# Sums of routed experts loaded, added and stored chunk by chunk, with four shared units ahead of the expert slots and four behind

## The chip, the core and the metric

The kernel runs on one core of a Trainium2 chip. The metric is the device time of one execution in microseconds (us). The engines are TensorE (PE, with its weight loads as PEld), VectorE (DVE), ScalarE (ACT), GpSimd (POOL) and SyncE (SP, which here only issues DMAs); the core has 16 DMA engines.

## What is computed

The input x is 64 sequences of 64 tokens, 128 wide: 4096 tokens. A gated cross-attention block adds to x, then a gated mixture of experts does. Only the second block matters here:

```python
gates = jax.nn.sigmoid(xf @ Wg)                     # 8 experts
vals, idx = jax.lax.top_k(gates, TOP_K)             # TOP_K = 2
vals = vals / vals.sum(axis=-1, keepdims=True)
w = jnp.zeros((T, E), x.dtype).at[jnp.arange(T)[:, None], idx].add(vals)
shared = jax.nn.silu(xf @ Ws1) * (xf @ Ws3) @ Ws2   # every token
h = jax.nn.silu(jnp.einsum('td,edf->tef', xf, We1)) * jnp.einsum('td,edf->tef', xf, We3)
routed = jnp.einsum('tef,efd,te->td', h, We2, w)    # two experts of each token
out = (shared + routed) / (N_SHARED + TOP_K)
...
x = x + jnp.tanh(g_ffn[0]) * out                    # xf is the layer-normed x, T = 4096 tokens, hidden width 256
```

So each token gets one shared-expert row and two routed rows, the latter with a weight each.

## The kernel before

**Stages.** The first 228 us or so are attention and routing, 32 tiles of 128 tokens. Then comes a row of *units* (`UNITS` of them). A *shared* unit applies the shared expert to one chunk of 512 tokens (`CT`; there are `NC` = 8 chunks). A *slot* unit applies one routed expert to rows gathered for it: 27 slots (`SLOTS`), s = 0 to 26, of 512 rows (12 of them) or 256 rows (15 of them). Slots 0 to 6 hold the first 256 rows of experts 0 to 6, slots 7 to 25 hold what is left of all experts, and slot 26 the first rows of expert 7. `AHEAD` = 5 shared units come first, then all slots, then the other 3 shared units.

**One unit on the engines.** PE transposes the gathered rows of a slot (`turn_rows`, L1449), multiplies up (`up`, L1409 to L1411), multiplies down (`down`, L1435 to L1437), and transposes the result of the unit before (`turn_sums`, L1460). ACT takes the transposed rows (`high_rows`, L887), the silu (`silu`, L874), the high half of the hidden values (`high`, L881) and the result of down (`take_sums`, L894). DVE forms the low halves (`low_rows`, L1208; L1190), the product (L1183), and takes each unit's sums (`add_sums`): for a shared unit it adds them into `x_sb` (L1219), for a slot it copies them to a buffer (L1224), and POOL then stores them by indirect DMA to each token's row in DRAM, `token_sums` (`scatter_sums`, L763). Each engine runs its own program in the order of the code; semaphores join them.

**What the slots wait for.** POOL writes the normed rows of all tiles to `expert_rows` in DRAM by 64 indirect DMAs (`scatter`, L683). SP loads the rows of a slot from there (`load_rows`, L553): those of slots 0 to 6 once the first 24 tiles have landed, or all of them if the expert's share asks for it; those of slots 7 to 25 only once all 64 DMAs have landed.

**Buffers.** The transposed rows of a slot go into chunk s % `XT` of `xT_hi` and `xT_lo`, whose chunks 0 to `XT` - 1 belong to finished shared units; chunks `XT` to `AHEAD` - 1 hold a fourth set of expert weights. `got2` is `xT_lo` again, `got1` is `c_sb`, which held the gathered rows.

**The end.** Every token has two routed rows, the lower one in the first half of `token_sums`, the higher one in the second. SP loads the 8 chunks of lower rows into `got1`, then the 8 chunks of higher rows into `got2` (`load_sums`, L589). ACT scales the lower rows by the token's weight (`scale_sums`, L919, 32 instructions). DVE (`combine`) adds the lower rows of all chunks (L1248, 8 instructions), then scales and adds the higher rows of all chunks (L1254, 32 instructions), and SP stores each finished chunk (L604).

Of the kernel before, what the change touches and what calls it, by code (L numbers as in the profile page):

```python
# [5 lines left out]
ALU = mybir.AluOpType  # L6
# [6 lines left out]
P = 128  # L13
# [16 lines left out]
def gated_attention_and_experts(nc, x, ctx_in, g_xattn, g_ffn, ln1_g, ln1_b, ln2_g, ln2_b,  # L30
# [11 lines left out]
    CH = 4  # L42
    NC = NT // CH
    CT = CH * P
# [7 lines left out]
    T = B * L  # L52
# [16 lines left out]
    XALL = -(-XROWS // (P * ZROWS)) * P * ZROWS  # L69
    WBUF = 4  # L70
    OWN = 3
    XT = 3
    YBUF = 4
    RING = 6
    XBUF = 4
    SHARED = NC
    AHEAD = 5
    EARLY = 3
    LB = 4
    MVS = 4 * LB  # L80
    UNITS = SHARED + SLOTS
# [16 lines left out]
    ys = nc.dram_tensor("token_sums", (YROWS, D), F32).ap()  # L98

    with ExitStack() as stack:  # L100
# [7 lines left out]
        x_sb = sb("x_sb", [P, NT, D])  # L108
# [46 lines left out]
        top2 = sb("top2", [P, NT])  # L155
# [53 lines left out]
        got1 = c_sb[:, :, :].rearrange("p t d -> p (t d)")[:, 0:NT * D].rearrange("p (t d) -> p t d", d=D)  # L209
        got2 = xT_lo[:, :, :].bitcast(F32).rearrange("p c (k d) -> p (c k) d", d=D)  # L210
# [78 lines left out]
        g_ready = sem("g_ready")  # L289
# [25 lines left out]
        y_taken = sem("y_taken")  # L315
        ys_stored = [sem(f"ys{i}_stored") for i in range(YBUF)]
        second_found = sem("second_found")
        scaled = sem("scaled")
        shares_ready = sem("shares_ready")
        got_lower = [sem(f"got_lower{c}") for c in range(NC)]  # L320
        got_higher = [sem(f"got_higher{c}") for c in range(NC)]
        lower_added = sem("lower_added")
# [50 lines left out]
        def unit_of_chunk(c):  # L373

            return c if c < AHEAD else c + SLOTS

# [127 lines left out]
        def _(sp):  # L504
# [77 lines left out]
                if found_of(s) is not None and found_of(s) + WBUF < DYN:  # L582
                    load_weights(found_of(s) + WBUF)

            def load_sums(to, at, landed):
                for c in range(NC):
                    if to is got2 and c >= AHEAD:
                        sp.wait_ge(g_ready, FIRST_PIECE[unit_of_chunk(c) + 1])
                    sp.dma_start(to[:, c * CH:(c + 1) * CH, :].rearrange("p t d -> p (t d)"),  # L589
                                 ys[at + c * CT:at + (c + 1) * CT, :].rearrange("(p r) d -> p (r d)", p=P)).then_inc(  # L590
                                     landed[c], 16)

            sp.wait_ge(rows_lo, SLOTS)
            for m in range(YBUF):
                sp.wait_ge(ys_stored[m], all_stores(m, 1))
            load_sums(got1, 0, got_lower)
            sp.wait_ge(y_ready, unit_of(SLOTS))
            for m in range(YBUF):
                sp.wait_ge(ys_stored[m], all_stores(m))
            load_sums(got2, T, got_higher)  # L600
            for c in range(NC):
                o = slice(c * CH, (c + 1) * CH)
                sp.wait_ge(result_ready, c + 1)
# [179 lines left out]
        def _(act):  # L783
# [92 lines left out]
            def high(n):  # L876
                for q in pieces_of(n):
                    act.wait_ge(h_done, q + 1)
                    if q >= 4:
                        act.wait_ge(y_ready, UNIT_OF[q - 4] + 1)  # L880
                    act.activation(h_hi[:, q % 4, :], h[:, q % 2, :], ACT.Copy).then_inc(h_hi_done, 1)  # L881
# [7 lines left out]
            def take_sums(n):  # L889
                act.wait_ge(y_ready, n + 1)  # L890
                if n >= 2:
                    act.wait_ge(y_turned, n - 1)
                w = columns(n)
                act.activation(yT[:, n % 2, 0:w], ps[:, 4 + n % 2, 0:w], ACT.Copy).then_inc(yT_ready, 1)  # L894
# [5 lines left out]
            def unit(n):  # L900
                if n == TAIL_UNIT:
                    gate_exponentials(NG - 1)
                turned, raised = turned_in(n), raised_in(n)
                for slot in turned:
                    high_rows(slot)
                for one in raised:
                    silu(one)
                for one in raised:
                    high(one)
                take_sums(n)  # L910

            def scale_sums():

                for c in range(NC):
                    act.wait_ge(got_lower[c], 16)
                    if c == 0:
                        act.wait_ge(shares_ready, 1)
                    for i in range(c * CH, (c + 1) * CH):
                        last = act.activation(got1[:, i, :], got1[:, i, :], ACT.Copy, scale=top1[:, i:i + 1])  # L919
                    last.then_inc(scaled, 1)  # L920

            attention_steps(step, first)
            expert_units(unit)
            scale_sums()

        @block.vector
        def _(dve):
# [298 lines left out]
            def unit(n):  # L1226
# [13 lines left out]

                hidden(raised_in(n), sums)

            def combine():
                dve.wait_ge(y_taken, UNITS)
                for c in range(NC):
                    dve.wait_ge(scaled, c + 1)
                    o = slice(c * CH, (c + 1) * CH)
                    dve.tensor_tensor(x_sb[:, o, :], x_sb[:, o, :], got1[:, o, :], ALU.add).then_inc(lower_added, 1)  # L1248
                dve.wait_ge(shares_ready, 1)
                for c in range(NC):  # L1250
                    dve.wait_ge(lower_added, c + 1)
                    dve.wait_ge(got_higher[c], 16)
                    for i in range(c * CH, (c + 1) * CH):
                        last = dve.scalar_tensor_tensor(out=x_sb[:, i, :], in0=got2[:, i, :], scalar=top2[:, i:i + 1],  # L1254
                                                        in1=x_sb[:, i, :], op0=ALU.mult, op1=ALU.add)
                    last.then_inc(result_ready, 1)

            for i in range(0, LB, 2):
                first_stats([i, i + 1])
                first_aggregates([i, i + 1])  # L1260
            attention_steps(step, lambda: hidden([0], lambda: None))
            expert_units(unit)
            add_sums(UNITS - 1)
            combine()

        @block.tensor
# [252 lines left out]
```

## Time and profile before

| | |
|---|---|
| runs, median of 3 | 403.06 us (399.54 to 404.37) |
| profiled execution | 403.95 us |
| its span, first to last instruction | 402.2 us |
| busy PE / PEld / DVE | 333.4 / 260.1 / 323.7 us |
| busy ACT / POOL | 249.6 / 264.7 us |

The rows further down come from the profiled execution; their times count from the start of its span. Busy shares are averages over stages that differ; the change touches the stretch from about 240 us on.

### The profile page before, as it was taken

Reading aid. Unit: us, or ns where it says so; the run is one execution under the profiler, and the core shown is the slowest. Engines: PE = TensorE matmul, PEld = TensorE weight load, DVE = VectorE, ACT = ScalarE, POOL = GpSimd, SP = SyncE. Lnnn points to the kernel's source line nnn. Section 1 sums busy time; section 2 is a strip of 40 time slices with the busy share of each in tenths; the row PEclk is TensorE's granted clock in tenths of the full one; section 3 lists DMA queues with packets and bytes.
Section 4 is the critical chain, followed back from the end, with each engine's and each line's share of the span. In section 5 each row is a group of like instructions: output and inputs, shape, how many; then the busy total and the mean of one; then the engine's idle time right before and its main releaser. Section 6 shows DMA issues by size and latency. Waiting matters only on the chain.

```text
span 402.2 us, 10850 instructions
## 1 busy us (share of the span) xinstructions
PE 333.4 (83%) x3758; PEld 260.1 (65%) x3758; DVE 323.7 (80%) x864; ACT 249.6 (62%) x592; POOL 264.7 (66%) x372
## 2 busy tenths in 40 slices
PE   0599999999979999899985687998999999888800
PEld 0266667666747777677765465897888888777600
DVE  3378999889998999999998297898677777765667
ACT  1256788888865877567755433666666666555680
POOL 3384686768745798688775876776477777777200
PEclk9999999999997999699998596999999999999965
DMA  3969299991100000001010113855677766741747
GB/s 85 296 200 402 76 383 389 398 358 45 42 2 2 17 28 28 17 23 35 23 33 19 45 52 86 310 168 159 191 248 264 243 237 235 273 172 51 255 183 209
DMA packets 40468, 63.13 MB, mean 157 GB/s; under 512 B 5888, under 2 KB 25216, under 8 KB 40416
## 3 DMA queue, kind: packets, MB, share of 16 engines
q1 hardware_dynamic: 34288, 52.81, 38.0%
q0 software_dynamic: 4544, 9.38, 7.1%
q8 instruction: 30, 0.49, 0.5%
q10 hardware_dynamic: 1584, 0.27, 0.4%
q14 instruction: 22, 0.18, 0.1%
HBM read 17.39 MB, written 30.11 MB: 118 GB/s over the span
## 4 chain that ended last, share of the span: by engine, by line
PE 50%; POOL 12%; DVE 12%; issue 12%; ACT 10%; DMA 3%; DVEq 0%; SPq 0%; ACTq 0%; POOLq 0%
POOL expert_rows L683 9%; PE ps L1350 6%; PE ps L1409 5%; PE ps L1411 5%; PE ps L1410 5%; PE ps L1301 4%; PE ps L1339 3%; PE ps L1369 2%; ACT c_sb L919 2%; PE ps L1360 2%; PE ps L1437 2%; PE ps L1436 2%; PE ps L1435 2%; DVE row_max L1117 2%; PE ps L1460 2%
## 5 line engine op out<-in xcount | busy, mean ns | idle before, releaser
L683 POOL DMA_INDIRECT expert_rows<-c_sb,pos x64 | 64.9, 1014 | 18.8 <-issue 16.6
L1183 DVE TENSOR_TENSOR prob<-ps,probT 128x512 f32<-128x512 f32 x55 | 37.5, 690 | 26.8 <-ACT probT L874 13.2
L874 ACT ACTIVATE probT<-ps 128x512 f32<-128x512 f32 x55 | 32.6, 599 | 32.6 <-PE ps L1411 25.4
L725 POOL TENSOR_TENSOR k_mask<-k_st,head_mask 128x512 f32<-128x512 f32 x32 | 33.6, 1049 | 27.8 <-ACT k_st L838 27.6
L1117 DVE TENSOR_REDUCE row_max<-ps 128x16 f32<-128x1024 f32 x32 | 39.1, 1222 | 13.4 <-PE ps L1301 13.1
L1301 PE MATMUL ps<-k_mask,qT 32*64 32x256 f32 x512 | 44.7, 420 | 5.3 <-DVE prob L1123 4.5
L763 POOL DMA_INDIRECT token_sums<-probT,y_at x38 | 38.0, 1000 | 16.4 <-issue 10.4
L763 POOL DMA_INDIRECT token_sums<-prob,y_at x40 | 40.1, 1002 | 13.3 <-issue 11.3
L881 ACT ACTIVATE h_hi<-prob 128x512 fp32r<-128x512 f32 x55 | 34.4, 629 | 21.4 <-DVE prob L1183 21.4
L846 ACT ACTIVATE probT<-ps 128x512 f32<-128x512 f32 x64 | 35.1, 595 | 9.1 <-PE ps L1350 9.0
L1123 DVE TENSOR_TENSOR prob<-ps,row_max 128x1024 f32<-128x1024 f32 x32 | 39.2, 1224 | 1.1
L1190 DVE TENSOR_TENSOR h_lo<-prob,h_hi 128x512 fp32r<-128x512 f32 x55 | 36.1, 690 | 3.6 <-ACT h_hi L881 3.3
L808 ACT ACTIVATE prob<-prob 128x1024 f32<-128x1024 f32 x32 | 33.8, 1057 | 6.5 <-DVE prob L1123 6.4
L1350 PE MATMUL ps<-ident,prob 128*128 128x128 f32 x256 | 35.9, 287 | 0.0
L1350 PEld LDWEIGHTS ps<-ident,prob 128*128 128x128 f32 x256 | 31.5, 150 | 0.0
L1160 DVE RECIPROCAL inv_sum<-ps 128x128 f32<-128x128 f32 x32 | 30.3, 946 | 0.7 <-PE ps L1386 0.7
L1409 PE MATMUL ps<-xT_hi,w_hi 128*128 128x512 f32 (+1 forms) x64 | 24.5, 383 | 5.4 <-DVE prob L1183 4.1
L737 POOL TENSOR_TENSOR xT_lo<-xT_f,xT_hi 128x128 fp32r<-128x128 f32 x32 | 15.1, 471 | 18.4 <-ACT xT_f L861 18.4
L1409 PE MATMUL ps<-xT_hi,wbuf_hi 128*128 128x512 f32 (+1 forms) x60 | 21.9, 365 | 2.2 <-issue 2.2
L1301 PEld LDWEIGHTS ps<-k_mask,qT 32*64 32x64 f32 x512 | 13.9, 136 | 14.7 <-issue 9.9
L1411 PE MATMUL ps<-xT_hi,w_lo 128*128 128x512 f32 (+1 forms) x64 | 23.2, 363 | 0.0
L1410 PE MATMUL ps<-xT_lo,w_hi 128*128 128x512 f32 (+1 forms) x64 | 23.2, 362 | 0.0
(207 smaller groups left out, 971.5 us busy)
## 6 DMA issues: line engine op xcount, KB each, us to landing
expert_rows<-zeros SPq DMA_DIRECT2D x35, 520.0 KB, 5.6
wbuf_hi<-w_hi SPq DMA_DIRECT2D x15, 384.0 KB, 2.7
wbuf_lo<-w_lo SPq DMA_DIRECT2D x15, 384.0 KB, 3.3
c_sb<-expert_rows SPq DMA_DIRECT2D x12, 260.0 KB, 2.9
w_raw<-in_L_ffn_We_dram SPq DMA_DIRECT2D x24, 128.0 KB, 4.6
c_sb<-token_sums SPq DMA_DIRECT2D x8, 256.0 KB, 4.3
xT_lo<-token_sums SPq DMA_DIRECT2D x8, 256.0 KB, 5.1
out_dram<-x_sb SPq DMA_DIRECT2D x8, 256.0 KB, 2.4
```

Source lines behind the costliest of these rows:

```text
L683: pool.indirect_dma_start(out=xs, out_offset=bass.IndirectOffsetOnAxis(pos[:, k, i:i + 1], 0), in_=c_sb[:, i, :], in_offset=None).then_inc ...
L763: pool.indirect_dma_start(out=ys, out_offset=bass.IndirectOffsetOnAxis(y_at[:, s, k:k + 1], 0), in_=yrows(s)[:, k * D:(k + 1) * D], in_off ...
L846: act.activation(probT[:, m, pairs, :].rearrange("p h q -> p (h q)"), p_pT[:, half, :], ACT.Copy).then_inc(probT_done, 1)
L1117: dve.tensor_reduce(row_max[:, b, :], p_s, AX_X, ALU.max).then_inc(max_done, 1)
L1123: dve.tensor_tensor(prob[:, b, :, :], p_s, row_max[:, b, :].unsqueeze(2).broadcast_to([P, HEADS, L]), ALU.subtract).then_inc(s_shifted, 1)
L1183: dve.tensor_tensor(h[:, q % 2, :], ps[:, up_bank(q, 1), :], act_g[:, q % 2, :], ALU.mult).then_inc(h_done, 1)
L1190: dve.tensor_tensor(h_lo[:, q % 4, :], h[:, q % 2, :], h_hi[:, q % 4, :].bitcast(F32), ALU.subtract).then_inc(low_done, 1)
L1301: last = pe.matmul(ps[o, 2 + g, HG * L * part:HG * L * (part + 1)], qT[c, b, o], k_mask[c, b, s, :, :].rearrange("p h k -> p (h k)"), star ...
L1350: last = pe.transpose(ps[:, 4 + half, (hp % 4) * P:(hp % 4 + 1) * P], flat[:, hp * P:(hp + 1) * P], ident[:, :])
L1409: pe.matmul(o, w_up(n, False, which, f), xT_hi[:, c, 0:w], start=True, stop=False)
L1410: pe.matmul(o, w_up(n, False, which, f), xT_lo[:, c, 0:w], start=False, stop=False)
L1411: last = pe.matmul(o, w_up(n, True, which, f), xT_hi[:, c, 0:w], start=False, stop=True)
```

## The change

`AHEAD` goes from 5 to 4, so that the shared unit of chunk 4 stands behind the slots, and `XT` from 3 to 2, so that slot rows alternate between two chunks instead of three (the fourth set of weights moves to chunks 2 and 3). At the end, SP loads three chunks of lower rows, then alternates higher and lower ones; ACT scales four chunks of lower rows ahead of the last unit's `take_sums`; DVE alternates between adding a chunk of lower rows and a chunk of higher rows, and takes the last unit's sums two chunks before the end of that.

```diff
-    XT = 3
+    XT = 2
...
-    AHEAD = 5
+    AHEAD = 4
     EARLY = 3
+    LOWER_FIRST = 3
+    SCALED_FIRST = 4
...
-            load_sums(got1, 0, got_lower)
+            for c in range(LOWER_FIRST):
+                load_sums(got1, c)
             sp.wait_ge(y_ready, unit_of(SLOTS))
             for m in range(YBUF):
                 sp.wait_ge(ys_stored[m], all_stores(m))
-            load_sums(got2, T, got_higher)
+            for c in range(NC):
+                if c >= AHEAD:
+                    sp.wait_ge(g_ready, FIRST_PIECE[unit_of_chunk(c) + 1])
+                load_sums(got2, c)
+                if c + LOWER_FIRST < NC:
+                    load_sums(got1, c + LOWER_FIRST)
...
                 for one in raised:
                     high(one)
+                if n == UNITS - 1:
+                    scale_sums(range(SCALED_FIRST))
                 take_sums(n)
...
-            scale_sums()
+            scale_sums(range(SCALED_FIRST, NC))
...
+            def add_lower(c):
+
+                dve.wait_ge(scaled, c + 1)
+                dve.wait_ge(y_taken, unit_of_chunk(c) + 1)
+                o = slice(c * CH, (c + 1) * CH)
+                dve.tensor_tensor(x_sb[:, o, :], x_sb[:, o, :], got1[:, o, :], ALU.add).then_inc(lower_added, 1)
+
+            def add_higher(c):
+
+                if c == 0:
+                    dve.wait_ge(shares_ready, 1)
+                dve.wait_ge(lower_added, c + 1)
+                dve.wait_ge(got_higher[c], 16)
+                for i in range(c * CH, (c + 1) * CH):
+                    last = dve.scalar_tensor_tensor(out=x_sb[:, i, :], in0=got2[:, i, :], scalar=top2[:, i:i + 1],
+                                                    in1=x_sb[:, i, :], op0=ALU.mult, op1=ALU.add)
+                last.then_inc(result_ready, 1)
...
             def combine():
...
+                add_lower(0)
+                for c in range(NC - 1):
+                    if c == NC - 2:
+                        add_sums(UNITS - 1)
+                    add_lower(c + 1)
+                    add_higher(c)
+                add_higher(NC - 1)
...
             expert_units(unit)
-            add_sums(UNITS - 1)
             combine()
```

PE, where the second shared unit ends and the fourth begins (L1435 to L1437 are `down` of the second, L1409 and L1410 the start of `up` of the fourth). Before:

```order
L1435 MATMUL ps<-h_hi,w_hi 128x512 [waits low_done]
L1436 MATMUL ps<-h_hi,w_lo 128x512
L1437 MATMUL ps<-h_lo,w_hi 128x512
L1409 MATMUL ps<-xT_hi,w_hi 128x512 [waits h_done,xT_lo_ready]
L1410 MATMUL ps<-xT_lo,w_hi 128x512
```

The same place after (21 lines further down in the code: L1456 to L1458 are `down`, L1470 `turn_rows`, L1430 `up`):

```order
L1456 MATMUL ps<-h_hi,w_hi 128x512 [waits low_done]
L1457 MATMUL ps<-h_hi,w_lo 128x512
L1458 MATMUL ps<-h_lo,w_hi 128x512
L1470 MATMUL ps<-ident,c_sb 128x128 [waits slots_ready,xrows0_in]
L1470 MATMUL ps<-ident,c_sb 128x128
L1430 MATMUL ps<-xT_hi,w_hi 128x512 [waits h_done,xT_lo_ready]
```

The transposes of slot 0, with their wait for its rows, now stand ahead of the up matmuls of the fourth shared unit; before they stood ahead of those of the fifth.

DVE, from the add of the last-but-one shared unit on. Before (L1219 adds a shared unit's sums, L1248 adds lower rows, L1254 higher rows; the rows that go on to chunk 7 are left out):

```order
L1219 SCALAR_TENSOR_TENSOR x_sb<-ps,gate,x_sb 128x512 [waits y_turned] x2
L1248 TENSOR_TENSOR x_sb<-x_sb,c_sb 128x512 [waits scaled,y_taken]
L1248 TENSOR_TENSOR x_sb<-x_sb,c_sb 128x512 [waits scaled] x7
L1254 SCALAR_TENSOR_TENSOR x_sb<-xT_lo,top,x_sb 128x128 [waits got_higher0,lower_added,shares_ready]
L1254 SCALAR_TENSOR_TENSOR x_sb<-xT_lo,top,x_sb 128x128 x3
L1254 SCALAR_TENSOR_TENSOR x_sb<-xT_lo,top,x_sb 128x128 [waits got_higher1,lower_added]
```

After (L1228, L1257 and L1266 are the same three), the start:

```order
L1228 SCALAR_TENSOR_TENSOR x_sb<-ps,gate,x_sb 128x512 [waits y_turned]
L1257 TENSOR_TENSOR x_sb<-x_sb,c_sb 128x512 [waits y_taken,scaled] x2
L1266 SCALAR_TENSOR_TENSOR x_sb<-xT_lo,top,x_sb 128x128 [waits got_higher0,lower_added,shares_ready]
L1266 SCALAR_TENSOR_TENSOR x_sb<-xT_lo,top,x_sb 128x128 x3
L1257 TENSOR_TENSOR x_sb<-x_sb,c_sb 128x512 [waits y_taken,scaled]
L1266 SCALAR_TENSOR_TENSOR x_sb<-xT_lo,top,x_sb 128x128 [waits got_higher1,lower_added]
```

and the end:

```order
L1228 SCALAR_TENSOR_TENSOR x_sb<-ps,gate,x_sb 128x512 [waits y_turned]
L1257 TENSOR_TENSOR x_sb<-x_sb,c_sb 128x512 [waits y_taken,scaled]
L1266 SCALAR_TENSOR_TENSOR x_sb<-xT_lo,top,x_sb 128x128 [waits got_higher6,lower_added]
L1266 SCALAR_TENSOR_TENSOR x_sb<-xT_lo,top,x_sb 128x128 x3
L1266 SCALAR_TENSOR_TENSOR x_sb<-xT_lo,top,x_sb 128x128 [waits got_higher7,lower_added]
```

The higher rows of a chunk now follow one chunk behind its lower rows, and the sums of the last unit have moved behind the higher rows of chunk 5.

ACT, the end of its units. Before (L894 is `take_sums`, here of the last two units, L919 `scale_sums`):

```order
L894 ACTIVATE k_mask<-ps 128x512 [waits y_turned,y_ready] x2
L919 ACTIVATE c_sb<-c_sb,top 128x128 [waits shares_ready,got_lower0]
L919 ACTIVATE c_sb<-c_sb,top 128x128 x3
L919 ACTIVATE c_sb<-c_sb,top 128x128 [waits got_lower1]
L919 ACTIVATE c_sb<-c_sb,top 128x128 x3
```

After (L901 is `take_sums`, L928 `scale_sums`; of the first four chunks the first and the last are shown as they end and begin):

```order
L901 ACTIVATE k_mask<-ps 128x512 [waits y_turned,y_ready]
L928 ACTIVATE c_sb<-c_sb,top 128x128 [waits shares_ready,got_lower0]
...
L928 ACTIVATE c_sb<-c_sb,top 128x128 [waits got_lower3]
L928 ACTIVATE c_sb<-c_sb,top 128x128 x3
L901 ACTIVATE k_mask<-ps 128x512 [waits y_turned,y_ready]
L928 ACTIVATE c_sb<-c_sb,top 128x128 [waits got_lower4]
```

The last unit's `take_sums` has moved behind the scaling of four chunks.

## Rows read from the trace of the kernel before

**Rows 1.** The chain of waits that ended last, 266 to 402 us: start, duration, piece.

```profile
267.05 2.30 DMA expert_rows<-c_sb,pos
269.52 2.69 DMA c_sb<-expert_rows
272.25 0.66 PE ps L1449 x4
...
380.89 6.23 ACT c_sb L919 x21
...
396.83 2.62 DVE x_sb L1254 x10
```

**Rows 2.** Timeline of PE, 244 to 273 us: start, duration, line, operation, idle before.

```profile
244.03 0.76 PE L1409 MATMUL ps<-xT_hi,w_hi 128*128 128x512 f32 x1 [4.15 <-DVE prob L1183]
...
251.21 0.38 PE L1449 MATMUL ps<-ident,c_sb 128*128 128x128 f32 x2
251.34 0.48 PE L1409 MATMUL ps<-xT_hi,w_hi 128*128 128x512 f32 x1
...
254.27 0.41 PE L1449 MATMUL ps<-ident,c_sb 128*128 128x128 f32 x2
...
271.78 0.28 PE L1436 MATMUL ps<-h_hi,w_lo 128*128 128x256 f32 x1
271.90 0.28 PE L1437 MATMUL ps<-h_lo,w_hi 128*128 128x256 f32 x1
```

**Rows 3.** Stretches: length, busy PE, PEld, DVE, ACT, POOL, granted clock, DMA share, GB/s.

```profile
228.00:232.00 4.00, 4.00 (x10) 3.15 (x11) 1.91 (x9) 3.39 (x4) 3.25 (x4) 0.50 0.15 50
...
244.00:249.30 5.30, 5.27 (x13) 4.03 (x14) 3.70 (x8) 2.23 (x4) 2.55 (x4) 0.50 0.21 56
249.30:256.40 7.10, 7.10 (x38) 5.73 (x37) 5.09 (x15) 3.88 (x8) 5.58 (x6) 0.99 0.83 289
256.40:272.00 15.60, 15.60 (x127) 15.14 (x125) 14.50 (x43) 10.99 (x23) 12.25 (x12) 1.00 0.64 211
381.00:382.00 1.00, 0.65 (x4) 0.42 (x4) 0.26 (x1) 1.00 (x4) 0.00 (x0) 1.00 1.07 412
```

**Rows 4.** Timeline of SP's DMA issues, 247 us and from 374 us on.

```profile
247.07 3.22 SPq L553 DMA_DIRECT2D c_sb<-expert_rows  x4
...
374.05 3.68 SPq L589 DMA_DIRECT2D c_sb<-token_sums  x8
378.78 3.65 SPq L589 DMA_DIRECT2D xT_lo<-token_sums  x8
392.13 7.72 SPq L604 DMA_DIRECT2D out_dram<-x_sb  x8
```

**Rows 5.** DMA issues by line: count, KB each, median us to landing.

```profile
c_sb<-expert_rows SPq DMA_DIRECT2D x15, 130.0 KB, 2.5
...
xT_lo<-token_sums SPq DMA_DIRECT2D x8, 256.0 KB, 5.1
```

**Rows 6.** Timeline of PE at the last shared unit, 372 to 378 us.

```profile
372.81 0.40 PE L1409 MATMUL ps<-xT_hi,w_hi 128*128 128x512 f32 x1
...
375.55 0.60 PE L1460 MATMUL ps<-ident,k_mask 128*128 128x128 f32 x4
...
377.15 0.40 PE L1437 MATMUL ps<-h_lo,w_hi 128*128 128x512 f32 x1
```

**Rows 7.** Timeline of ACT, 377 to 391 us.

```profile
377.70 0.58 ACT L894 ACTIVATE k_mask<-ps 128x512 f32<-128x512 f32 x1
...
380.89 9.44 ACT L919 ACTIVATE c_sb<-c_sb,top 128x128 f32<-128x128 f32 x32
```

**Rows 8.** Timeline of DVE, 379 to 400 us.

```profile
379.02 0.75 DVE L1219 SCALAR_TENSOR_TENSOR x_sb<-ps,gate,x_sb 128x512 f32<-128x512 f32 x1
381.74 0.75 DVE L1219 SCALAR_TENSOR_TENSOR x_sb<-ps,gate,x_sb 128x512 f32<-128x512 f32 x1 [1.97 <-PE ps L1460]
...
384.52 0.69 DVE L1248 TENSOR_TENSOR x_sb<-x_sb,c_sb 128x512 f32<-128x512 f32 x1 [0.47 <-ACT c_sb L919]
...
390.36 0.69 DVE L1248 TENSOR_TENSOR x_sb<-x_sb,c_sb 128x512 f32<-128x512 f32 x1 [0.47 <-ACT c_sb L919]
390.97 8.48 DVE L1254 SCALAR_TENSOR_TENSOR x_sb<-xT_lo,top,x_sb 128x128 f32<-128x128 f32 x32
```

**Rows 9.** Timeline of POOL, first and last store of routed sums (78 in all).

```profile
268.32 1.24 POOL L763 DMA_INDIRECT token_sums<-prob,y_at  x1 [0.30 <-issue]
...
374.84 0.96 POOL L763 DMA_INDIRECT token_sums<-probT,y_at  x1 [0.30 <-issue]
```

More of the change, by code:

```diff
@@ L583, in _, with load_sums @@
                     load_weights(found_of(s) + WBUF)
[L585 to L591, printed above, removed]
+            def load_sums(to, c):
+                at, landed = (0, got_lower) if to is got1 else (T, got_higher)
+                sp.dma_start(to[:, c * CH:(c + 1) * CH, :].rearrange("p t d -> p (t d)"),
+                             ys[at + c * CT:at + (c + 1) * CT, :].rearrange("(p r) d -> p (r d)", p=P)).then_inc(
+                                 landed[c], 16)
             sp.wait_ge(rows_lo, SLOTS)
@@ L909, in unit, with scale_sums @@
                     high(one)
+                if n == UNITS - 1:
+                    scale_sums(range(SCALED_FIRST))
                 take_sums(n)
-            def scale_sums():
-                for c in range(NC):
+            def scale_sums(chunks):
+                for c in chunks:
                     act.wait_ge(got_lower[c], 16)
@@ L1241, in unit @@
                 hidden(raised_in(n), sums)
-            def combine():
[L1244 to L1256, printed above, removed]
+            def add_lower(c):
[12 more added lines that the diff above has]
+                last.then_inc(result_ready, 1)
+            def combine():
+                add_lower(0)
[5 more added lines that the diff above has]
+                add_higher(NC - 1)
             for i in range(0, LB, 2):
```

## Prediction

> **What bounds the kernel now.** I read the chain of waits first, then the timelines of the engines at its two joints, then the stretches of clock and DMA. The chain shows where the routed part begins: POOL's last row store lands, SP loads the rows of slot 7, and PE turns them at 272.25 us [rows 1]. PE itself was through with slot 6 almost then: the last two matmuls before start at 271.78 and 271.90, 0.12 apart, so PE was free at about 272.0 [rows 2]. Two chains, the row stores and PE, end there 0.2 us apart. From there to the last matmuls the chain is mostly PE; POOL's 78 stores of routed sums begin at 268.32 in any case, behind the row stores, and end at 375.8 [rows 9]. After the matmuls the chain is ACT scaling the lower rows (9.44 us for 32) and then DVE adding the higher ones (8.48 us for 32), one after the other [rows 1, 7, 8].
>
> **The front: a shared unit less ahead of slot 0.** PE takes the fourth shared unit at 244.03, turns slot 0 at 251.21, takes the fifth from 251.34, and turns slot 1 at 254.27 [rows 2]. With four units ahead, the transposes of slot 0 stand ahead of the fourth unit. Its rows are asked for at 247.07, after the row stores of the first 24 tiles, and such a load lands in 2.5 us [rows 4, 5]: 249.6 us. So PE doesn't wait 4.15 us there (239.9 to 244.03), but 9.7, and loses the place in which it had done the fourth unit. Transposes 0.4, then the twelve up matmuls of the fourth unit. These ran at half clock before, behind the 4.15 us wait: granted 0.50, the 1.2 GHz level, from 244.0 to 249.3, and 0.99 after [rows 3]. Behind a longer wait I take the same 5.3 us. Slot 1 is then turned at 249.6 + 0.4 + 5.3 = 255.3, which is 1.0 later than before. If the clock comes back as after 228 us, where the half-clock stretch was about 4 us [rows 3], some 8.5 matmuls are slow and the rest take 0.23: 0.4 + 3.8 + 0.8 gives 254.6, or 0.3 later. I take the middle, 0.7. Nothing is won: the unit left out is eaten by the wait for rows. From slot 1 to slot 7 the instructions are the same as before and PE has no gap (7.10 of 7.10 and 15.60 of 15.60 us busy [rows 3]), so it reaches slot 7 0.7 later; 0.2 of that lies under the wait for the row stores. **Front: +0.5** (0.1 to 0.8).
>
> The Trainium skill (TensorE: Matmul & The Clock Gate, section on what's actually happening) says that the throttled clock is the default and activity releases it, which speaks against opening a longer wait on PE. The trace agrees: 0.50 behind the 4.15 us wait. If the clock did not fall, the fourth unit would take half of 5.3 us, slot 1 would be turned before 254.27, the front would cost nothing, and the sum below would be 0.5 lower.
>
> **Slots 7 to 26.** The same order as before, so they carry the 0.5 on. An earlier arrival of slots 0 to 6 could not help: slot 7's rows land no sooner, and POOL's stores start no sooner. **Two chunks of slot rows** instead of three: ACT may write the rows of slot s only when the up matmuls of slot s - 2 are done, before s - 3. In the row of full slots those ended one whole unit earlier; at slots 2 and 21 ACT's next instruction is the silu of that same up and waits for it anyway. I cost it at nothing. Were the cover not there, each of 12 full slots would wait for one up pass of 2.74 us (372.81 to 375.55 [rows 6]), 33 us in all.
>
> **The back: a shared unit more.** The order of the units behind slot 26 is the old one with one round more: up 2.74, transposes 0.35, down. In the last complete round up starts at 372.81 and the last down matmul at 377.15, which takes 0.23 [rows 6]: 4.57 us, all on PE and on the path. DVE and ACT have less to do in a round than that. The wait of 1.97 us on DVE before the last unit's add [rows 8] is where it would have to be hidden, and that add depends on it. **Back: +4.6.** The shift of everything behind is 5.1.
>
> **The combine.** Before: DVE starts the add of the last-but-one unit at 379.02 and ends the last higher add at 390.97 + 8.48 = 399.45 [rows 8], 20.4 us. In between it waits for the last unit (1.97), then 0.47 per chunk for ACT, which begins only after its last `take_sums`. After: ACT starts scaling right behind the last-but-one `take_sums` (377.70 + 0.58 [rows 7]) and needs 4 x 0.295 = 1.18 per chunk. DVE needs per chunk 0.61 for the lower add (390.36 to 390.97 [rows 8]) and 8.48 / 8 = 1.06 for the four higher ones, 1.67 together. So ACT, with one `take_sums` of 0.58 in between, stays ahead and DVE is the bound. Its sum: add of the last-but-one unit 0.75, a wait for the second scaled chunk (378.28 + 2.36 = 380.64 against 379.02 + 0.75 + 0.61 = 380.38) 0.3, eight lower adds 4.9, 32 higher adds 8.5, the last unit's add 0.75: 15.2 us. The last unit's sums, 3.5 us late on ACT, are asked for ten microseconds later. **Combine: -5.2 to -5.3.** What follows, the last store of a chunk up to the end of the span (399.45 to 402.2), stays 2.75.
>
> **The loads** must not be late. Five lower loads now wait for the last slot's stores, 378.78 instead of 374.05 [rows 4], and 13 follow one another at 3.65 / 8 = 0.46 us per issue. With 5.1 us to landing [rows 5], the fourth lower chunk (second in that row) lands at 378.78 + 0.5 + 0.5 + 5.1 = 384.9. ACT wants it at 378.28 + 5.1 + 3 x 1.18 = 386.9. The last higher chunk lands near 390 and is wanted at 398. At the 412 GB/s of that stretch [rows 3] 13 x 262 KB take 8.3 us, so the queue drains in time as well. Cost nothing, with 2 us in hand for ACT. The stores of finished chunks come 1.67 apart instead of 1.06 and hinder nothing (before, 8 within 7.7 us [rows 4]).
>
> **Sum**: +0.5 + 4.6 - 5.3 = -0.2 us. Span 402.0; the profiled execution lies 1.75 above its span, so 403.7 against 403.95. That execution was 0.9 above the median of the three runs, so on their scale **402.9 us**: no change that can be told. Below some 2% (8 us) a measurement of this kernel can't tell a change from none, the three runs alone being 1.2% apart.
>
> **Rivals.**
> The moved unit is free: the slots do start earlier and something I don't see lets slot 7 follow (its rows landing before 272, or the PE gaps behind slot 20 taking the unit up). Then only the combine counts: 402.9 - 4.6 - 0.5 = 397.8. For it, PE is idle in places there; against it, the chain through slot 7 begins with POOL's row stores, which the change doesn't touch, and the order behind slot 26 is fixed. 1 in 10.
> Slower: PE stays at half clock longer behind the 9.7 us wait than behind 4.15. Each microsecond more of it delays slot 1 by half of one; another 5.3 gives +2.7, 405.6. It decides from slot 1 turned later than 255.2. Nothing in the trace shows such a long cold stretch. Rows landing half a microsecond later than the median work the same way. 13 in 100.
> The alternation doesn't work as written: loads land more than 3 us later than the row says, since higher and lower rows now share the DMA engines with the first output stores; then DVE waits for chunks in order, and half of the combine's gain is lost: 405.5. 5 in 100.
> The forecast, 402.9 with 1.5 to either side: 72 in 100.
>
> **Range.** The mechanism's bounds are 402.5 to 403.2 from the front, 405.6 and 397.8 from the rivals; the runs of before lie 3.5 below and 1.3 above their median. 399.2 to 405.6 leaves out the free unit and half of the slower cases. Faster by 2% (below 395.0) would need the free unit and more: 4 in 100. Slower by 2% (above 411.1) a failure of the two-chunk cover at several slots: 4 in 100.
>
> **What would show it.** PE idle from 239.9 to near 249.6, then half clock for 4 to 5.3 us; slot 7 turned at 272.3 to 273.1; the last down matmul near 385; ACT's first scaling near 383.4; DVE from about 384 to 399 without gaps above 0.3. Wrong if slot 7 comes later than 273.5 or DVE stands waiting for loads inside the combine.

## The result, and the profile after

The changed kernel takes **405.21 us** (median of 20 runs, 402.95 to 407.07), the kernel before 402.53 us in the same comparison (20 runs, 399.54 to 404.37): ratio 1.0067, 95% interval 1.0047 to 1.0088. So it is slower by 2.7 us, 0.7%, where I had forecast -0.2 us. The time lies in the range, but not on the side of the forecast. A loss this small can be told from none here, although the prediction said that below 2% it couldn't.

The profiled execution took 406.55 us with a span of 403.4, so 3.15 us lie outside the span, where it was 1.75. What the prediction worked out step by step can be followed in it.

**The front.** Timeline of PE of the changed kernel: start, duration, line, operation, idle before.

```profile
248.99 0.69 PE L1470 MATMUL ps<-ident,c_sb 128*128 128x128 f32 x2 [9.67 <-DMA c_sb<-expert_rows]
...
253.49 0.38 PE L1470 MATMUL ps<-ident,c_sb 128*128 128x128 f32 x2
...
272.07 0.60 PE L1470 MATMUL ps<-ident,c_sb 128*128 128x128 f32 x4
```

Stretches of PE in it: length, busy time, granted clock, DMA share, GB/s.

```profile
246.00:252.00 6.00, 3.01 (x8) 0.50 0.53 141
252.00:258.00 6.00, 6.00 (x40) 0.99 0.97 358
```

The wait for slot 0's rows is 9.67 us (forecast 9.7), and the clock is at its lower level, 1.2 GHz, behind it. But it comes back about 3 us later instead of 4 to 5.3, slot 1 is turned at 253.49 (254.27 in [rows 2]), and slot 7 at 272.07 (272.25 in [rows 1]). The front cost nothing.

**The back.** Timeline of PE of the changed kernel, first up matmul of the last three shared units.

```profile
370.34 0.40 PE L1430 MATMUL ps<-xT_hi,w_hi 128*128 128x512 f32 x1
...
374.68 0.39 PE L1430 MATMUL ps<-xT_hi,w_hi 128*128 128x512 f32 x1
...
379.24 0.39 PE L1430 MATMUL ps<-xT_hi,w_hi 128*128 128x512 f32 x1
```

Two rounds, 4.34 and 4.56 us apart; ACT's `take_sums` begin 4.57 apart there (379.56 and 384.13). From the first up matmul of slot 26 to DVE's add of the last-but-one unit it is 24.06 us (361.40 to 385.46), and 19.53 before (359.49 to 379.02). So the round that is added costs 4.5 us, where [rows 6] gave 4.6.

**The combine.** Timeline of DVE of the changed kernel, answering [rows 8].

```profile
385.46 0.75 DVE L1228 SCALAR_TENSOR_TENSOR x_sb<-ps,gate,x_sb 128x512 f32<-128x512 f32 x1
386.12 0.68 DVE L1257 TENSOR_TENSOR x_sb<-x_sb,c_sb 128x512 f32<-128x512 f32 x1
387.08 0.69 DVE L1257 TENSOR_TENSOR x_sb<-x_sb,c_sb 128x512 f32<-128x512 f32 x1 [0.28 <-ACT c_sb L928]
387.69 1.14 DVE L1266 SCALAR_TENSOR_TENSOR x_sb<-xT_lo,top,x_sb 128x128 f32<-128x128 f32 x4
...
397.00 0.75 DVE L1228 SCALAR_TENSOR_TENSOR x_sb<-ps,gate,x_sb 128x512 f32<-128x512 f32 x1
```

From the add of the last-but-one unit at 385.46 to the end of the last higher add at 400.65 it is 15.19 us (forecast 15.2; 20.4 before). The one wait is 0.28 us, for the second scaled chunk (forecast 0.3); no load is late. The end of the span follows 2.75 us later, as forecast.

So the back and the combine came out as summed, the front 0.5 better, and the span is still longer by 1.2 us than in the profile of before. The difference is where I had made no sum. Slots 8 to 24 are turned at the times of before, within 0.03 us. Slot 25 is 2.66 us late. Timeline of the changed kernel there, SP's weights loads and the first up matmul of two slots:

```profile
346.12 0.50 SPq L567 DMA_DIRECT2D wbuf_hi<-w_hi  x1
...
346.37 0.36 PE L1430 MATMUL ps<-xT_hi 128*128 128x256 f32 x1 [1.12 <-issue]
...
346.74 1.02 SPq L567 DMA_DIRECT2D wbuf_lo<-w_lo  x1
...
350.99 0.41 PE L1430 MATMUL ps<-xT_hi,wbuf_hi 128*128 128x256 f32 x1 [1.79 <-issue]
```

The same in the kernel before:

```profile
346.69 0.53 SPq L565 DMA_DIRECT2D wbuf_lo<-w_lo  x1
...
349.86 0.35 PE L1409 MATMUL ps<-xT_hi,wbuf_hi 128*128 128x256 f32 x1 [0.66 <-issue]
```

The slots here are the half ones (256 columns, one each 3.6 us). There are four sets of weights, and a slot's weights are asked for when the slot four before is through (`load_weights`). So each half slot from 342 us on waits for weights issued just ahead of it. The profile names "issue" for this wait, that is nothing it can see; but in the kernel before these weights land 3.1 us after their issue, and PE starts 3.17 us after it. In e3_units below, which has the same longer wait, they land 4.2 us after their issue and PE starts 4.28 us after it. In the changed kernel the issue of the same load takes 1.02 us instead of 0.53, and PE waits 1.79 instead of 0.66. Behind that wait PE's clock falls. Stretches of PE: of the changed kernel,

```profile
350.00:354.00 4.00, 3.02 (x15) 0.64 0.77 284
```

and of the kernel before:

```profile
350.00:354.00 4.00, 3.17 (x26) 1.00 0.78 287
```

Together they make the 1.9 us by which slot 26 and all that follows is late.

What else is in that place is found in the DMA queues: a stretch of PE's code, fetched by a queue for instructions. In the changed kernel, window 346 to 347 us (queue, kind: packets, MB, share of the 16 engines):

```profile
q8 instruction: 1, 0.02, 5.9%
```

In the kernel before the window 341 to 342 has it:

```profile
q8 instruction: 1, 0.02, 10.2%
```

The whole page has 30 of them with 0.49 MB, 16 KB each. That this queue carries PE's code is seen in the experiments: where 44 to 96 instructions are added to PE alone (e6, e7, e9 to e12), its fetches move or a fetch is added, and the page counts 31. The moved unit's 22 matmuls are code as well. With one unit less ahead of the slots, the same fetch (the last but one of the 30) comes 5 us later: at 346.3 instead of 341.2 us, ahead of an issue of weights that is waited for.

### The profile page after: what moved, and what is told of

Its sections match the earlier page's. It is cut to its first block, busy times and chain, and to the rows that moved or that the text cites. A ratio compares the mean times of both kernels' runs of the same rounds, so it can differ in the third digit from the quotient of the medians.

```text
span 403.4 us, 10856 instructions
## 1 busy us (share of the span) xinstructions
PE 333.3 (83%) x3758; PEld 260.2 (65%) x3758; DVE 323.2 (80%) x864; ACT 249.8 (62%) x592; POOL 263.4 (65%) x372
## 4 chain that ended last, share of the span: by engine, by line
PE 55%; DVE 14%; issue 11%; ACT 8%; POOL 8%; DMA 2%; SPq 0%; DVEq 0%; POOLq 0%; ACTq 0%
PE ps L1430 6%; PE ps L1432 6%; PE ps L1431 6%; PE ps L1371 6%; POOL expert_rows L690 5%; PE ps L1322 5%; PE ps L1360 3%; PE ps L1456 2%; PE ps L1458 2%; PE ps L1457 2%; PE ps L1390 2%; PE ps L1481 2%; PE ps L1381 2%; PE ps L1470 2%; DVE row_max L1126 2%
## 5 line engine op out<-in xcount | busy, mean ns | idle before, releaser
L690 POOL DMA_INDIRECT expert_rows<-c_sb,pos x64 | 63.9, 998 | 18.8 <-issue 16.6
L1430 PE MATMUL ps<-xT_hi,w_hi 128*128 128x512 f32 (+1 forms) x64 | 24.0, 374 | 1.2 <-DVE prob L1132 1.2
L1430 PE MATMUL ps<-xT_hi,wbuf_hi 128*128 128x512 f32 (+1 forms) x60 | 22.5, 374 | 2.8 <-issue 2.8
L1481 PE MATMUL ps<-ident,k_mask 128*128 128x128 f32 x110 | 18.2, 278 | 6.4 <-ACT k_mask L901 6.4
L752 POOL TENSOR_TENSOR w_lo<-w_raw,w_hi 128x256 fp32r<-128x256 f32 x27 | 19.1, 729 | 6.0 <-DVE c_sb L1146 6.0
```

Of the source, the lines that this page charges most:

```text
L690: pool.indirect_dma_start(out=xs, out_offset=bass.IndirectOffsetOnAxis(pos[:, k, i:i + 1], 0), in_=c_sb[:, i, :], in_offset=None).then_inc ...
L1430: pe.matmul(o, w_up(n, False, which, f), xT_hi[:, c, 0:w], start=True, stop=False)
```

## The experiments

All times are medians in us. Ratio is to the kernel before in the same comparison (for the changed kernel, its first); span and outside (time minus span) are medians over the runs.

| kernel | time | ratio (95%) | span | outside |
|---|---|---|---|---|
| before, all runs that list spans (95) | 402.39 | | 400.6 | 1.75 |
| changed, all runs (26) | 405.48 | 1.0067 (1.0047 to 1.0088) | 402.4 | 3.15 |
| e1_again | 402.58 | 1.0010 (0.9980 to 1.0039) | 400.75 | 1.75 |
| e2_combine | 398.39 | 0.9909 (0.9877 to 0.9940) | 396.65 | 1.77 |
| e3_units | 408.76 | 1.0152 (1.0116 to 1.0187) | 406.9 | 1.88 |
| e4_two | 402.64 | 1.0009 (0.9984 to 1.0034) | 400.85 | 1.78 |
| e5_again_after | 406.35 | 1.0090 (1.0068 to 1.0112) | 402.75 | 3.33 |
| e6_after_shift | 403.87 | 1.0039 (1.0022 to 1.0055) | 401.7 | 2.17 |
| e7_before_shift | 413.68 | 1.0274 (1.0253 to 1.0295) | 411.9 | 1.78 |
| e8_lower_all | 399.44 | 0.9922 (0.9900 to 0.9945) | 397.7 | 1.74 |
| e9_after_shift74 | 403.08 | 1.0016 (0.9994 to 1.0039) | 400.9 | 2.17 |
| e10_after_tail | 404.87 | 1.0051 (1.0028 to 1.0074) | 402.75 | 2.10 |
| e11_before_shift44 | 403.12 | 1.0032 (1.0008 to 1.0056) | 401.35 | 1.77 |
| e12_before_tail | 403.16 | 1.0011 (0.9996 to 1.0025) | 401.45 | 1.71 |
| e13_after_lower_all | 405.77 | 1.0081 (1.0056 to 1.0106) | 402.65 | 3.19 |
| e14_after_five | 397.97 | 0.9886 (0.9834 to 0.9939) | 396.2 | 1.77 |

**The scale: before once more (e1_again).** No edit.

> The kernel before, unchanged, as a scale: ratio 1.000 within 0.3%, span 1.7 to 3 us below the time. Theory A (back +4.6 and combine -5.2 as forecast; the missing 2 us is a weights wait with a clock drop at slots 23 to 25 that belongs to the changed kernel): no half clock between 340 and 356 us here. Rival B (that stretch is chance and hits either kernel): it may show here as well. Rival C (the loss lies behind the last output store, outside the span): time minus span is about 1.8 here against 2.3 to 3.3 in the changed kernel.

It agrees with before. There is no half clock from 264 us to 384, when the matmuls of the units are done, and there are waits of 0.88, 0.90, 0.84 and 0.44 at the half slots. So that stretch isn't chance that hits either kernel alike.

**The combine alone (e2_combine).** The changed kernel with

```diff
-    XT = 2
+    XT = 3
-    AHEAD = 4
+    AHEAD = 5
```

> Only the interleaved loads, scalings and adds; five units ahead and three chunks of slot rows as before. Theory A: -5.2 us, some 397.3, ratio 0.987, with 15.2 us from the add of the last-but-one shared unit to the end of the last higher add, and no half clock behind slot 7. Rival C (the loss comes with the interleaved end): only -2.5 to -3.5, 399 to 400, with a longer time outside the span. Rival D (interleaving gains in the trace but the last load or store sets the end): within 1 us of before.

It gains 3.9 us and not 5.2, and is faster than both kernels. The time outside the span is that of before (1.77), so rival C falls here. From the add of the last-but-one unit to the end of the last higher add it takes 16.11 us (376.98 to 393.09), and not 15.2: 0.9 of the 1.3 us that are missing. Timeline of DVE in it:

```profile
379.24 1.14 DVE L1266 SCALAR_TENSOR_TENSOR x_sb<-xT_lo,top,x_sb 128x128 f32<-128x128 f32 x4
...
381.48 1.14 DVE L1266 SCALAR_TENSOR_TENSOR x_sb<-xT_lo,top,x_sb 128x128 f32<-128x128 f32 x4 [0.50 <-DMA xT_lo<-token_sums]
...
383.44 1.14 DVE L1266 SCALAR_TENSOR_TENSOR x_sb<-xT_lo,top,x_sb 128x128 f32<-128x128 f32 x4 [0.22 <-DMA xT_lo<-token_sums]
```

Chain of waits of the same run:

```profile
371.14 1.38 POOLq L102
372.83 3.63 DMA token_sums<-probT,y_at
378.39 4.96 DMA xT_lo<-token_sums
383.71 0.87 DVE x_sb L1266 x3
```

Without the unit more behind, DVE comes to the higher rows before they are there. They can't be loaded before POOL's last store has landed, and the chain leads back through POOL's stores to 355 us. In the changed kernel the added unit hides this. So the two halves of the change don't add up as they stand: the combine gave its whole 5.2 us only behind a unit that is itself late. None of the theories named this wait.

**The units alone (e3_units).** The kernel before with

```diff
-    XT = 3
+    XT = 2
-    AHEAD = 5
+    AHEAD = 4
```

> Only four shared units ahead and four behind, with two chunks of slot rows; the loads, scalings and adds in the old order. Theory A: +4.6 for the fourth unit behind, and +1.9 more if the weights wait at slots 23 to 25 belongs to this part: 407 to 409, ratio 1.011 to 1.016. Rival C (loss belongs to the interleaved end): +4.6 alone or less, 407. Rival B (chance): +4.6 in the mean, runs spread by 2 us.

+6.5 us: theory A with its 1.9. The place is the same as in the changed kernel, with the old combine. Timeline:

```profile
347.09 1.03 SPq L565 DMA_DIRECT2D wbuf_lo<-w_lo  x1
...
351.37 0.36 PE L1409 MATMUL ps<-xT_hi,wbuf_hi 128*128 128x256 f32 x1 [1.79 <-issue]
```

**Two chunks of slot rows alone (e4_two).** The kernel before with `XT = 2`.

> Only two chunks of slot rows in place of three, five units ahead as before. My sum gave it 0: 402.5, ratio 1.000 within 0.3%. Rival E (two chunks make the turned rows late at slots late in the row, so that weights are freed later and PE drops its clock there): +1.5 to +2.5, 404 to 405, with a wait of over 1 us of PE between 340 and 356.

No change, no half clock in the slots: rival E falls, and the forecast's zero for this part stands. So the wait at the slots comes with the four units ahead.

**The changed kernel again (e5_again_after).** No edit.

> The changed kernel again, beside the same runs of before as the others, to see whether the 3.1 us outside its span belong to it. Theory A (moved code fetch, inside the span): span near 402.1, half clock again behind 351, and 1.8 us outside the span as in all other kernels: 403.9. Rival C (part of the loss lies outside the span): 3.1 us outside again, 405.2.

Two things. The 3.1 us outside the span belong to the kernel: rival C holds for this part of the loss. And the same issue takes 1.04 us and the same wait is 1.78, but this time the clock stayed up. Stretch of PE in it:

```profile
350.00:354.00 4.00, 4.00 (x35) 1.00 0.70 261
```

From the first up of this slot to that of slot 26 it takes 9.02 us here (349.03 to 358.05), 10.41 in the first profile (350.99 to 361.40), and 9.63 in before (349.86 to 359.49). So the wait, longer by 1.1 us, costs half a microsecond by itself, since the waits behind it are shorter; with the clock's fall it costs 1.9. Of the six profiles with a wait of 1.8 us, four have the fall (0.63 to 0.78 granted in the 4 us stretch behind) and two have not (e5_again_after and e13_after_lower_all, 1.00); what decides it isn't shown.

**The fetch moved (e6_after_shift, e9_after_shift74).** The changed kernel with waits that are long met, ahead of slot 0, two in an instruction:

```diff
                 s = slot_of(n)
+                for _ in range(96 if s == 0 else 0):
+                    pe.wait_ge(xT_f32_ready, NT - 4)
```

> The changed kernel with 48 more instructions on TensorE's sequencer, all waits that are long met, in the 9.7 us in which it stands idle ahead of slot 0: as many as a shared unit has. They move the boundaries of TensorE's 16 KB code fetches back by one unit. Theory A (the fetch at 346 us delays the weights of the slot that waits for them, and the wait of 1.8 us lets the clock fall): the fetch goes back to 341 and the next to 357 or so, the wait ahead of that slot falls from 1.8 to 0.7 us, no half clock between 349 and 358, span 1.9 us below the changed kernel's: some 400.3. Rival F (the wait and the clock come from the order of units or the four units behind, whatever the fetch): nothing changes, span 402 or more.

The fetch moved to 340.6, and the wait moved with it, one slot up. Timeline:

```profile
340.61 1.37 SPq L567 DMA_DIRECT2D xT_lo<-w_lo  x1
...
344.71 0.36 PE L1430 MATMUL ps<-xT_hi 128*128 128x256 f32 x1 [1.83 <-issue]
```

By number this run went against theory A (span 401.7, not 400.3), but not for rival F, which had the wait where it was. 26 instructions more (`range(148 ...)`) bring the fetch clear of both issues.

> The changed kernel with 74 in place of 48 added instructions ahead of slot 0. With 48 the fetch came at 340.6 us, within a tenth of the next weights issue (340.61, which took 1.37 us in place of 0.52), so the wait only moved one slot up. 26 more instructions move it 1.5 us further up, into the stretch ahead of that issue where it lies in the kernel before. Theory A: fetch near 339, all weights issues 0.55 us or less, no wait of TensorE above 1.2 us between 338 and 358, no half clock there, span 400.3 (that of before, with the forecast's -0.2). Rival F (four units behind, whatever the fetch): span 401.6 or more, and a wait of 1.8 us again.

Fetch at 338.2; timeline:

```profile
343.00 0.52 SPq L567 DMA_DIRECT2D xT_lo<-w_lo  x1
...
346.14 0.36 PE L1430 MATMUL ps<-xT_hi 128*128 128x256 f32 x1 [0.32 <-issue]
...
346.73 0.53 SPq L567 DMA_DIRECT2D wbuf_lo<-w_lo  x1
...
349.86 0.35 PE L1430 MATMUL ps<-xT_hi,wbuf_hi 128*128 128x256 f32 x1 [0.89 <-issue]
```

Stretch:

```profile
350.00:354.00 4.00, 2.95 (x24) 1.00 0.79 283
```

From 338 us on all weights issues take 0.54 us or less, the longest wait is 1.05, the clock stays up, and the span is 400.9, against 402.4 of the changed kernel and 400.6 of before. That is 0.3 above before where the forecast had 0.2 below, which the spread of the spans (398.8 to 401.6) doesn't tell apart. Nothing but the place of the code was changed: 48 and 74 instructions that run in PE's idle time. Rival F falls.

**The same upon the kernel before (e7_before_shift, e11_before_shift44).** The same waits at the head of `up`, 192 for `n == AHEAD - 1` (the fifth unit), then 88 for `n == AHEAD - 2` (the fourth, which e11's expectation calls the third).

> The kernel before with 96 more such waits ahead of the last shared unit in front (idle 4.15 us there): two units' worth, so that the fetch that came at 358 comes at about 351, inside the stretch in which each half slot waits for weights loaded just ahead of it. Theory A: a weights issue of 1 us in place of 0.5, a wait of over 1.5 us of TensorE between 349 and 356, perhaps half clock behind it, +0.6 to +2 us: 403 to 404.5. Rival F: no such wait; the same time as before within 0.5 us, or a little more if the added waits don't fit in the idle time.

My mistake: the idle 4.15 us lies ahead of the fourth unit's up, not the fifth's, and the 96 instructions took 8.48 us on the path (timeline of PE):

```profile
259.12 0.77 PE L1409 MATMUL ps<-xT_hi,w_hi 128*128 128x512 f32 x1 [8.48 <-issue]
```

So its time says nothing on the fetch. Its fetches do: one at 346.5 lengthened the issue at 347.08 to 1.32 us, of weights that weren't waited for; one at 362.4, while weights were on their way, came with a wait of 1.37 us (363.09) where the same slot waits 0.76 to 0.97 in the other runs of the kernel before.

> The kernel before with 44 added instructions in its 4.15 us of idle time ahead of the third shared unit's up products (at some 0.09 us each, measured with the 96, they fit in). They bring the fetch that came at 358.1 forward by one half slot, to 354.5, while weights loaded at 353 are waited for, and the one of 341.2 to 337. Theory A: the wait of TensorE for the last half slot (0.73 us in before, 0.44 to 0.64 in the repeats) becomes 1.1 to 1.8 us, +0.5 to +1.5 us of span with the clock. Rival F: no wait above 1 us behind 350 and the span of before, 400.5.

The later fetch didn't move to 354.5 but came at 356.5, behind the last weights; the earlier one moved to 336.1 and lengthened the issue at 336.55 to 1.65 us, again of weights for later. No wait is above 0.97, as one would expect of fetches in such places, but the span is 0.75 above before all the same, and I have no row for that. As a test it failed. Against e1_again the two fetches moved by 3.6 and by 0 us, so where a fetch falls can't be worked out from the count of instructions alone; it has to be read from a trace.

What all traces say on the fetch, side by side (us; the fetch to the tenth in which it begins; issue is the longer of the weights issues next to it; waits are PE's at the half slots behind it):

| kernel | fetch | issue at, took | waits |
|---|---|---|---|
| before | 341.2 | 342.33, 0.53 | 1.14, 0.66, 0.83, 0.73 |
| e1_again | 339.7 | 340.87, 0.53 | 0.88, 0.90, 0.84, 0.44 |
| e2_combine | 339.6 | 340.52, 0.53 | 1.19, 0.61, 0.83, 0.53 |
| e4_two | 338.5 | 339.65, 0.53 | 0.88, 0.94, 0.78, 0.56 |
| e8_lower_all | 339.6 | 340.82, 0.53 | 0.83, 0.98, 0.80, 0.64 |
| e12_before_tail | 341.7 | 342.37, 0.53 | 1.02, 0.78, 0.76, 0.63 |
| e14_after_five | 341.1 | 342.19, 0.53 | 1.28, 0.53, 0.81, 0.54 |
| e9_after_shift74 | 338.2 | 338.04, 0.50 | 0.32, 0.32, 0.89, 1.05 |
| changed | 346.3 | 346.74, 1.02 | 1.79 |
| e3_units | 346.7 | 347.09, 1.03 | 1.79 |
| e5_again_after | 344.4 | 344.76, 1.04 | 1.78 |
| e10_after_tail | 346.7 | 347.07, 1.03 | 1.80 |
| e13_after_lower_all | 345.6 | 345.92, 1.03 | 1.79 |
| e6_after_shift | 340.6 | 340.61, 1.37 | 1.83 |
| e7_before_shift | 346.5 | 347.08, 1.32 | not waited for |
| e11_before_shift44 | 336.1 | 336.55, 1.65 | not waited for |

In these rows an issue that begins together with the fetch or up to 0.54 us behind it takes 1.02 to 1.65 us. One that begins 0.60 us or more behind takes 0.53, and one that was 0.2 us under way (e9) 0.50. All the long ones are the second of a slot's two weights issues. Earlier in the traces the first of the two begins 0.01 to 0.16 us behind a fetch five times and takes 0.50 to 0.52 us. And three second issues (0.88 to 1.07 us, near 255 us in the changed kernel, e10 and e13) have no fetch of this queue near them. So a fetch just ahead is neither enough for every issue nor the only thing that lengthens one.

**The loads' order (e8_lower_all).** The combine alone, with `LOWER_FIRST = NC`.

> The interleaved combine alone (five units ahead, three chunks), but with all eight lower loads ahead of the higher ones, as the kernel before issues them. In the run with three ahead VectorE waited 0.50 and 0.22 us for the second and third higher chunk. Theory G (the interleaved issue of the loads costs that 0.7 us of the combine's gain): no such wait, 0.5 to 0.7 us below it, 397.8. Rival (the slots' last stores, which all higher loads wait for, set it whatever the order): the same 398.4.

No gain: 1.0 us more, with intervals that touch, and 17.19 us (377.36 to 394.55) instead of 16.11 from the add of the last-but-one unit to the last higher add. Theory G falls. The waits didn't go, they became one. Timeline of DVE:

```profile
381.60 1.14 DVE L1266 SCALAR_TENSOR_TENSOR x_sb<-xT_lo,top,x_sb 128x128 f32<-128x128 f32 x4 [1.93 <-DMA xT_lo<-token_sums]
```

With higher chunks issued one behind the other, the first lands later (issued 377.32, waited for until 381.6) than with lower chunks between them (issued 376.60, there by 379.24). The rival holds in part: in either order the higher rows wait for the slots' last stores, but the order does count, by 1.1 us in these two traces.

**Where the time outside the span comes from (e10_after_tail, e12_before_tail, e13_after_lower_all, e14_after_five).** First the 74 instructions of e9 behind PE's last one instead:

```diff
             turn_sums(UNITS - 1)
+            for _ in range(148):
+                pe.wait_ge(xT_f32_ready, NT - 4)
```

> The changed kernel with the same 74 instructions, but behind TensorE's last instruction, where it is idle: the fetches in the slots stay where the change put them. Theory A: span as the changed kernel's (402.2), the wait of 1.8 us at the slot behind the fetch at 346 again. On the time outside the span: if it hangs on where the ends of the programs lie in the code, it falls from 3.1 to about 2 as with the 48 ahead of slot 0 (time 404.2); if it belongs to four units behind with the interleaved end, it stays 3.1 (405.3).

The span and the wait stay (402.75; 1.80 us), and the time outside falls to 2.10. So the two parts of the loss come at two places, and e9's gain in the span comes from where the fetch lies: it has as many instructions as this run, and its span is 1.85 us shorter beside the same runs of before.

> The kernel before with the same 74 instructions behind TensorE's last one. In the changed kernel they took 1 us off the time outside the span (3.1 to 2.1) and left the span as it was. If the time outside hangs on TensorE's program length as such, it changes here too (from 1.75 to about 2.1, as in the other two kernels with 74 more); if they only undo something of the changed kernel, it stays 1.75. Span 400.5 either way.

It stays, 1.71: they only undo something of the changed kernel. The span was to be 400.5 and is 401.45, beside 400.9 of before in the same comparison; the interval of the ratio (0.9996 to 1.0025) doesn't tell them apart. Then the changed kernel with `LOWER_FIRST = NC`, and with `AHEAD = 5`:

> The changed kernel with all eight lower loads ahead of the higher ones. It leaves TensorE's program as it is, so the fetch at 346 us and the wait of 1.8 us stay, and the loads are late enough in need here to cost nothing: span 402.2. On the time outside the span: if the interleaved issue of the loads has to do with it, it falls from 3.1 to about 1.8; if the units' order with the interleaved adds does it, it stays 3.1.

> The changed kernel with five shared units ahead (two chunks of slot rows and the interleaved end kept). As in the run with the combine alone: fetch near 341, no wait above 1.2 us at the half slots, VectorE waiting for higher loads at the end, span 396.6. Time outside the span 1.8 if it takes four units behind together with the interleaved end, 3.1 if two chunks with the interleaved end are enough.

3.19 and 1.77. So it takes four units ahead together with the interleaved adds; the order of the loads has no part in it, and two chunks with the interleaved adds are not enough.

Most of what it is can be read in the DMA queues, behind the last instruction. In the changed kernel, window 405 to 407 us, with the span's end at 403.4:

```profile
DMA packets 1, 0.02 MB, mean 8 GB/s; under 512 B 0, under 2 KB 0, under 8 KB 0
q8 instruction: 1, 0.02, 3.5%
```

That is one code fetch more, the 31st of PE's queue, 2.3 us behind the end. The three profiles with over 3 us outside (the changed kernel, e5, e13) have it, and nothing else moves there; in the other thirteen no packet moves behind the end. It takes 1.12, 1.04 and 1.24 us in the three, and the time outside is 3.15, 3.02 and 3.26: where the fetch is longer by 0.1, so is the time outside. In e10 the 31st fetch comes inside the span, window 392 to 393:

```profile
q8 instruction: 1, 0.02, 5.5%
```

So some 1.0 of the 1.4 us outside goes with the place of a code fetch, as the loss in the span does. The other 0.4 (2.10 to 2.17 in e6, e9 and e10 against 1.75) stays open. So does why these kernels ask for that packet, since PE has as many records in the changed kernel as in before.

e14 is the fastest of all, 397.97, and doesn't differ from e2 by more than the spread. Whoever wants the gain takes the combine and keeps the five units ahead.

## Why the prediction was wrong

- **Front**, +0.5: came out at 0 in the profile. The wait was as long as worked out, the clock came back after some 3 us where I took 4 to 5.3, and slot 7 was not late (272.07 against 272.25).
- **Back**, +4.6, and **combine**, -5.2 to -5.3: 4.5 and -5.2 in the changed kernel. By itself the combine gained only 3.9, by a wait for loads that the added unit hides (e2); the units by themselves cost 6.5, the back and the wait at the slots (e3).
- **Two chunks**, 0: right (e4).
- **Loads**, 0: right in the changed kernel. Without the added unit it would have been wrong: DVE waits 0.50 and 0.22 us for higher rows there (e2).
- **"Slots 7 to 26. The same order as before, so they carry the 0.5 on."** This is the step that failed. The order is the same, but each instruction stands one unit earlier in PE's program, and the code fetches do not move with the slots. One came upon a weights load that PE waits for: +1.5 us of span in the median (402.4 against 400.9 with the fetch moved away). I had costed the slots by the rows of shared units and of slot 7, and had not read that from 342 us on every slot waits for its weights, so that a load that lands later is waited for.
- **"The profiled execution lies 1.75 above its span"** was carried over to the changed kernel. It lies 3.15 above. These 1.4 us are half of the loss; some 1.0 of them goes with a code fetch behind the last instruction, and 0.4 stays open.
- The two signs that I had named for being wrong, slot 7 later than 273.5 and DVE waiting for loads inside the combine, didn't show. I had looked for the failure only where the sum had terms.

The sum by what was measured: -0.2 forecast, -0.5 of the front that wasn't, +1.9 at slots 23 to 25 (1.5 in the median), +1.4 outside, makes +2.2 to +2.6, against +2.7 measured. The +1.9 is that of a profile in which the clock fell, and whether it falls varies from one execution to the next.

How the fetch delays the issue isn't shown. That both use the same DMA engines is only suggested by the rows: the packet takes 0.95 us of one engine (5.9% of 16 engines in 1 us), and the issue is longer by 0.5 to 1.1. The Trainium skill (Runtime: NRT & Kernel Launch, section on instruction fetch mechanics) says that a sequencer fetches the next block of 256 instructions, 16 KiB, by a DMA queue of its own, and that crossing a block is mostly hidden. The packets here agree in size (0.49 MB / 30). It was not hidden in two places here: a load that PE waits for came 1.1 us later, and behind the last instruction some 1.0 us of device time goes with a fetch.

## What to carry to other kernels

Moving work from one place of a program to another moves the code of all between, and with it the code fetches; look for them (queues of kind "instruction") around the places where an engine waits for a DMA issued just ahead, and behind the end of the span. Where a stretch of the profile has waits that it can't explain ("issue"), find the load behind them before saying that the stretch stays as it is. And when two parts of a change are summed, ask of each what it does without the other: here one part's delay hid the other part's late loads.

## What I had not expected of the hardware

- The second of a slot's two weights issues on SP took 1.02 to 1.65 us instead of 0.53 where PE's code fetch began with it or up to 0.54 us ahead of it, in all eight traces where they met behind 335 us. The first of the two didn't (0.50 to 0.52, five times).
- After a wait of PE of 1.8 us the granted clock fell in four of six traces (0.63 to 0.78 over 4 us) and not in two (1.00).
- An instruction of PE that only waits for what is long there took about 0.088 us (8.48 us for 96).
- The time outside the span isn't a constant of a kernel family: 1.7 to 1.9 us in before and eight of the variants, 3.2 in the changed one and e13_after_lower_all, and 2.1 to 2.2 in the changed one with 48 or 74 more instructions on PE, wherever they stand. In the profiles with over 3 us it moves with one code fetch behind the last instruction.
